# Attention output's operands loaded during the last recurrence leaf, and the last output store awaited one stage later

**Profiler page.** One profiled execution on the slowest core, in us unless ns is written; L12 is line 12 of the kernel. 1 busy time (PEld: TensorE's weight loads), 2 busy tenths in 40 slices (PEclk: granted clock), 3 DMA queues, 4 the chain that ended last, 5 costly groups with the idle time before them and its releaser, 6 DMA issues. The chain is left out here.

```text
span 2642.1 us, 38959 instructions
## 1 busy us (share of the span) xinstructions
PE 2052.0 (78%) x11890; PEld 1410.0 (53%) x11890; DVE 1782.1 (67%) x4427; ACT 1175.3 (44%) x2737; POOL 943.9 (36%) x976
## 2 busy tenths in 40 slices
PE   7999999999367777766666564465799958898994
PEld 4555555554255555555455453354688833466673
DVE  4778877777577777887678776656555518774444
ACT  2555555555355555555455344344233310223442
POOL 1443444444322222222222222210344426345773
PEclk8999999999687887877778786778899979899896
DMA  2656665665346778999999999971422241208975
GB/s 88 123 116 122 124 121 117 124 124 116 99 120 164 191 204 226 234 249 248 252 280 278 278 295 260 295 198 48 164 88 87 87 174 56 66 14 255 288 200 141
DMA packets 637357, 443.50 MB, mean 168 GB/s; under 512 B 290581, under 2 KB 590581, under 8 KB 631925
## 3 DMA queue, kind: packets, MB, share of 16 engines
q1 hardware_dynamic: 522776, 269.31, 39.5%
q0 software_dynamic: 41248, 130.60, 19.0%
q10 hardware_dynamic: 73152, 41.45, 5.3%
HBM read 238.76 MB, written 194.04 MB: 164 GB/s over the span
## 5 line engine op out<-in xcount | busy, mean ns | idle before, releaser
L935 ACT ACTIVATE p_diag_o<-p_ident,p_gd 128x128 f32<-128x128 f32 x1152 | 360.7, 389 | 326.2 <-PE p_ps_o L891 324.7
L387 DVE SCALAR_TENSOR_TENSOR p_y<-p_ps_proj,p_w,p_y 128x508 f32<-128x508 f32 (+2 forms) x576 | 416.0, 741 | 115.3 <-ACT p_y L301 101.8
L891 PE MATMUL p_ps_o<-p_ws,p_diag_o 128*128 128x128 f32 x1792 | 333.5, 347 | 168.3 <-ACT p_diag_o L935 87.1
L891 PEld LDWEIGHTS p_ps_o<-p_ws,p_diag_o 128*128 128x128 f32 x1792 | 292.7, 247 | 236.4 <-DVE p_ws L627 85.6
L237 PE MATMUL p_ps_proj<-p_x,p_w 128*128 128x512 f32 x768 | 343.1, 597 | 2.7 <-ACT p_beta_t L292 2.7
L850 PE MATMUL p_ps_z<-p_turned,p_gcol 112*32 112x128 f32 x3584 | 149.6, 303 | 223.4 <-DMA p_turned<-history 223.1
L201 POOL TENSOR_TENSOR p_kq<-p_y,p_sig 128x512 f32<-128x512 f32 x128 | 162.5, 1274 | 377.7 <-ACT p_sig L312 377.1
L850 PEld LDWEIGHTS p_ps_z<-p_turned,p_gcol 112*32 112x32 f32 x3584 | 97.7, 119 | 286.6 <-DMA p_turned<-history 249.4
L571 DVE TENSOR_TENSOR p_ws<-p_ws,p_dec 128x128 f32<-128x128 f32 (+2 forms) x192 | 119.0, 620 | 183.3 <-PE p_ps_o L891 183.3
L577 DVE SCALAR_TENSOR_TENSOR p_zo<-p_ws,p_gd,p_zo 128x128 f32<-128x128 f32 x768 | 239.2, 346 | 3.4
L237 PEld LDWEIGHTS p_ps_proj<-p_x,p_w 128*128 128x128 f32 x768 | 142.1, 192 | 158.3 <-issue 155.0
(11 more groups left out here) (257 smaller groups left out, 3847.8 us busy)
## 6 DMA issues: line engine op xcount, KB each, us to landing
history<-p_hist SPq DMA_DIRECT2D x18, 2048.0 KB, 14.3
gram<-p_gram SPq DMA_DIRECT2D x64, 512.0 KB
p_w<-in_wguT SPq DMA_DIRECT2D x64, 480.0 KB
history_sums<-p_sums ACTq DMA_DIRECT2D x112, 256.0 KB, 5.2
p_zo<-history_sums POOLq DMA_DIRECT2D x28, 1024.0 KB, 11.7
decays<-p_dec SPq DMA_DIRECT2D x64, 256.0 KB, 2.3
beta_v<-p_bv SPq DMA_DIRECT2D x64, 256.0 KB, 2.5
p_dec<-decays POOLq DMA_DIRECT2D x32, 512.0 KB, 7.7
```

Source lines behind the costliest of these rows:

```text
L387: nc.vector.scalar_tensor_tensor(out=yv[:, :, s:], in0=pv[:, :, 0:T - s], scalar=par[j % 2][:, kind, TAPS - 1 - s:TAPS - s], in1=yv[:, :, ...
L891: nc.tensor.matmul(ps_o[s // 4 % 2][:, s % 4, :], diag_o[p // DO % NDO][:, p % DO, :], rows[:, r, :], start=(s % 4 == 0 and r == 0), stop= ...
L935: last = nc.scalar.activation(diag_o[n % NDO][:, p % DO, :], ident[:], ACT.Copy, scale=gd[g][:, r, s:s + 1])
```

**Timings so far.**

| | us |
|---|---|
| median of 3 runs | 2651.35 |
| lowest, highest | 2638.52, 2655.89 |
| the profiled execution, its own time | 2643.75 |
| its span in the profile | 2642.1 |
| mean granted TensorE clock | 0.867 |

**Computes.**

```python
def step(St, inp):
    kt, qt, vt, at, bt = inp
    Sk = jnp.einsum('bhij,bhj->bhi', St, kt)
    err = Sk - vt
    Sn = at[..., None] * St - (bt[..., None] * err)[..., None] * kt[:, :, None, :]
    ot = jnp.einsum('bhij,bhj->bhi', Sn, qt)
    return (Sn, ot)
_, outs = jax.lax.scan(step, S0, (k, q, v, a, beta))          # over 128 tokens
mu, var = out.mean(-1, keepdims=True), out.var(-1, keepdims=True)
o = (out - mu) * jax.lax.rsqrt(var + 1e-05) * ln_g + ln_b      # per head
g = jax.nn.sigmoid(x @ Wg.T).reshape(Bb, Ss, H, DV)
return (o * g).reshape(Bb, Ss, H * DV) @ Wo.T
# then: x = layernorm(x + that), and the long convolution on it
```

**Patch.** One tensor of 48 KB in each partition, `late`, is allocated around both stages. In the recurrence it is `hist[1]`; once the near rows of the last leaf have landed, SyncE loads `xT`, `wg` and `wo` into it, and the block ends only when they are in. The attention-output stage no longer loads them. The semaphore of group one's output stores moves out of the recurrence as well: GpSimd waits only for group zero's stores before the block ends, and SyncE waits for group one's in the next stage, behind the first loads.

```diff
+def gate_operands(late):
+    xT, wg, wo = (late[:, j * KT * TOK:(j + 1) * KT * TOK] for j in range(3))
+    return (xT.rearrange("p (k t) -> p k t", k=KT), wg.rearrange("p (k c) -> p k c", k=KT),
+            wo.rearrange("p (h n) -> p h n", h=H))
...
 # recurrence
-        hist = [m.sb(f"p2_hist{g}", [P, OLD, DH]) for g in range(GR)]
+        hist = [m.sb("p2_hist0", [P, OLD, DH])[:], late[:].rearrange("p (r i) -> p r i", i=DH)]
...
-        o_out = [m.sem(f"p2_o_out{g}") for g in range(GR)]
+        o_out = [m.sem("p2_o_out0"), last_out]
...
-            for g in range(GR):
-                pool.wait_ge(o_out[g], DMA * NCHUNK)
+            pool.wait_ge(o_out[0], DMA * NCHUNK)
...
 # recurrence, SyncE, behind its loop over the leaves
+            for i in range(2):
+                sp.wait_ge(near_in[i], LEAVES * ZB * DMA)
+            xT_sb, wg, wo = gate_operands(late)
+            sp.dma_start(xT_sb, xT.rearrange("(k p) t -> p k t", p=P)).then_inc(late_in, DMA)
+            sp.dma_start(wg, wgT.rearrange("(k p) c -> p k c", p=P)).then_inc(late_in, DMA)
+            sp.dma_start(wo, woT.rearrange("(h i) n -> i h n", i=DH)).then_inc(late_in, DMA)
+            sp.wait_ge(late_in, 3 * DMA)
...
 # attention_out, SyncE
-            sp.dma_start(xT_sb[:], xT.rearrange("(k p) t -> p k t", p=P)).then_inc(gate_in, DMA)
-            sp.dma_start(wg[:], wgT.rearrange("(k p) c -> p k c", p=P)).then_inc(gate_in, DMA)
             for b in range(PB):
                 sp.dma_start(o[b][:], o_dram[b, :, :, 0:DH].rearrange("h t i -> t h i")).then_inc(o_in[b], DMA)
             sp.dma_start(lg[:], ln_g).then_inc(consts, DMA)
             sp.dma_start(lb[:], ln_b).then_inc(consts, DMA)
-            sp.dma_start(wo[:], woT.rearrange("(h i) n -> i h n", i=DH)).then_inc(consts, DMA)
             for b in range(PB):
                 sp.dma_start(xr[b][:], x[b]).then_inc(x_in[b], DMA)
+            sp.wait_ge(last_out, DMA * NCHUNK)
             with sp.Fori(1, PAIRS) as p:
...
 # attention_out, TensorE and ScalarE
-            pe.wait_ge(gate_in, 2 * DMA)
-            pe.wait_ge(consts, 3 * DMA)
-            act.wait_ge(consts, 3 * DMA)
+            act.wait_ge(consts, 2 * DMA)
```

More of the change, by code:

```diff
@@ L417, in projections, with recurrence @@
     clear(nc, used)
-def recurrence(nc, a_dram, bv_dram, gram_dram, beta_dram, hist_dram, sums_dram, o_dram):
+def gate_operands(late):
+    xT, wg, wo = (late[:, j * KT * TOK:(j + 1) * KT * TOK] for j in range(3))
+    return (xT.rearrange("p (k t) -> p k t", k=KT), wg.rearrange("p (k c) -> p k c", k=KT),
+            wo.rearrange("p (h n) -> p h n", h=H))
+def recurrence(nc, late, last_out, xT, wgT, woT, a_dram, bv_dram, gram_dram, beta_dram, hist_dram, sums_dram, o_dram):
     GR = 2
@@ L470, in recurrence @@
         ps_o = [m.ps(f"p2_ps_o{i}", [P, 4, DH]) for i in range(2)]
+        late_in = m.sem("p2_late_in")
         zo_zero = m.sem("p2_zo_zero")
@@ L1051, with attention_out @@
 MOMENT_STEPS = 7
-def attention_out(nc, x, xT, o_dram, wgT, woT, ln_g, ln_b, x1_dram, x1T_dram):
+def attention_out(nc, late, last_out, x, o_dram, ln_g, ln_b, x1_dram, x1T_dram):
     PB = 2
@@ L1060, in attention_out @@
         m = Pool(nc, ctx)
-        xT_sb = m.sb("p3_xT", [P, KT, TOK])
-        wg = m.sb("p3_wg", [P, KT, H * DH])
-        wo = m.sb("p3_wo", [DH, H, D])
+        xT_sb, wg, wo = gate_operands(late)
         lg, lb = m.sb("p3_lg", [DH, 1]), m.sb("p3_lb", [DH, 1])
@@ L1084, in attention_out @@
         ps_x = [m.ps(f"p3_ps_x{b}", [P, 4, T]) for b in range(PB)]
-        gate_in = m.sem("p3_gate_in")
         consts = m.sem("p3_consts")
@@ L2231, in decoder_layer @@
     projections(nc, i["xT"], i["w_heads"], i["waT"], i["ba"], i["wbT"], i["bb_col"], i["bb_row"], a, bv, gram, beta)
-    recurrence(nc, a, bv, gram, beta, hist, scratch("history_sums", 2, P, 2 * C, DH), o)
-    spent = attention_out(nc, i["x"], i["xT"], o, i["wgT"], i["woT"], i["ln_g"], i["ln_b"], x1, x1T)
+    with ExitStack() as ctx:
+        m = Pool(nc, ctx)
+        late, last_out = m.sb("p2_late", [P, 3 * KT * TOK]), m.sem("p2_last_out")
+        recurrence(nc, late, last_out, i["xT"], i["wgT"], i["woT"], a, bv, gram, beta, hist,
+                   scratch("history_sums", 2, P, 2 * C, DH), o)
+        spent = attention_out(nc, late, last_out, i["x"], o, i["ln_g"], i["ln_b"], x1, x1T)
     with ExitStack() as ctx:
```

**Effect.** Run time stayed within half a per cent, down by 0.41%.

| | us |
|---|---|
| median of 20 runs, before | 2644.01 (2631.77 to 2656.04) |
| median of 20 runs, after | 2632.50 (2619.91 to 2650.20) |
| ratio, 95% interval | 0.9959 (0.9941 to 0.9977) |
| profiled execution, after: own time, span | 2628.68, 2627.1 |

The change makes the kernel faster by 0.41%, which is 10.8 us of 2644 (6.1 to 15.6 by the interval); the two medians themselves lie 11.5 us apart. The executions of either kernel lie over 24 us apart, so everything finer is read in the trace, as intervals between two instructions near the change.

A forecast was written before the change was run, and what follows sets the result against it. Bound first by a serial hand-over, then by TensorE: starting some 5 us earlier with head outputs first in queue shifts work 14.5 us; 2651.35 - 14.5 gives 2636.9. Predicted 2636 us, 8 times in 10 between 2624 and 2648.

The forecast's parts named there:

- the main mechanism: Attention-output stage: with xT, wg and wo loaded in the last leaf, head outputs lead their queue; VectorE starts 14.5 us earlier.
- the whole shift is carried to the end: From the first transposes on, TensorE is 97% busy and later stages are unchanged, so some 14.5 us reach the end.
- stage three can start about 4.5 us after 1840: Hand-over into attention output: without the last store's wait it starts near 1845 instead of 1849.9, some 5 us earlier.
- No wait is added on the path: Last leaf: three loads started near 1810 are in by 1831, before the leaf ends at 1838.
- The rival that TensorE's clock would eat the gain: Attention-output stage: clock 0.84 instead of 1.00 adds 27 us, total about 2664 us; chance of slower 0.03.
- 140 us of TensorE work in this stage: Attention-output stage: TensorE work assumed to grow by 27 us if the granted clock were 0.84 instead of 1.00.

**Why the time came out as forecast, and which step missed.**

The forecast was 2636 us and a gain of 14.5 us; measured were 2632.5 us and 10.8 us (ratio 0.9959, 0.9941 to 0.9977). The direction and the main mechanism held; one step of the path was wrong, another was sized low, and the last, that the whole shift is carried to the end, held only in part. That the time came within 4 us of the forecast is partly luck: the forecast subtracted its gain from 2651.35 us, a median of three runs, and the median of 20 is 7.3 us lower, while the gain was forecast too large.

**Main cause: 4 MB no longer stand in front of the first work of the attention-output stage.** Before, the first statistics came 16.7 us behind the stage's first load, since the head outputs stood behind xT and wg in one queue; after, 5.5 us. That is 11.2 us, and the operands held nothing up where they went: DMA was 9% busy in the last leaf, and the last of the three loads landed 18.2 us after its issue, 10.8 us before the leaf's last copy. With the early loads alone (GpSimd waiting for its last store again) the ratio was 0.9970 (0.9937 to 1.0004), which is 7.9 us but not clear of none; by the trace the path from the last copy to the end of the attention output was 7.8 us shorter. With only the order of the queue changed, head outputs first, the transposes came 6.1 us later: both TensorE's gates and VectorE's statistics need their operands early. This term had been forecast as 9.5 us (14.5 less the 5 of the earlier start: VectorE at 1852, 7 us behind a stage start at 1845); the head outputs took 5.5 us and not 7.

**The failed step: "stage three can start about 4.5 us after 1840".** It took what lies between the store's landing and the first load, 4.5 us, for fixed and said that the 6.1 us of the landing would drop out. Measured from store to first load: 10.6 us before, 9.0 after, so 1.6 us were gained and not 5. What fills the gap is GpSimd's drain, the instruction with which each engine ends a block and behind which the next stage starts. It took 3.65 us when it began behind the landed store (three kernels, each 3.648), and 7.8 us when it began right behind the store's issue (7.814 and 7.825 in two kernels). The 4.5 us were thus mostly this drain, and it grows when the wait in front of it is taken away: from the store's issue to the drain's end it was 10.0 us before (1839.25 to 1849.25, wait and drain) and is 7.9 after (1843.57 to 1851.5, drain alone). Of these 2.1 us another 0.5 went between the drain's end and the first load, 0.6 us before and 1.1 after; the kernels that load early have 1.0 to 1.1 us there behind GpSimd's drain and those that don't 0.6, and why is open. Like for like the moved wait is worth 2.0 us, both alone (10.62 to 8.59) and on top of the loads (11.06 to 9.04). That the drain was the limit is shown by taking the store from GpSimd: issued by SyncE, it let the stage start 2.5 us behind it, and the kernel took 2624.48 us, ratio 0.9936 (0.9904 to 0.9968). With GpSimd's drain begun over 33 us ahead of the last copy as well, the stage started 1.5 us behind the store. GpSimd's drain also shrank to 5.6 us when it issued a last store of half the size. With a store in flight the drain thus ended 1.8 us behind the landing, at 1024 KB and at 512. What GpSimd does in it is open: it isn't only the transfer, as 3.65 us remained behind a landed store and 5.1 us with nothing issued for some 28 us.

The profile invites the miss, since it shows the store on GpSimd as 1.20 us long and no drain among the instructions that count as busy. The Trainium skill, "Perfetto Trace Analysis", section "DMA Instruction — SWDGE (GPSIMD)", says that such a record ends when the last descriptor is written and not when the data has moved. The trace agrees: 1.20 us in the record, 6.1 us from issue to landing.

**What is lost at the end of the last leaf.** The last leaf is the last of the recurrence's 16 steps. Behind VectorE's last solved row TensorE multiplies once more, ScalarE copies the head outputs out of PSUM, and the last store waits for that last copy. These are the last solved row, the 16 matmuls behind it and, before, the last copy, then the window between row and copy, of the kernel before and of the kernel after:

```profile
1834.17 0.35 DVE L627 SCALAR_TENSOR_TENSOR p_w<-p_zo,p_beta,p_w 128x128 f32<-128x128 f32 x1
1834.57 2.05 PE L891 MATMUL p_ps_o<-p_w,p_diag_o 128*128 128x128 f32 x16 [1.67 <-ACT p_diag_o L935]
1837.52 0.59 ACT L974 COPY p_zo<-p_ps_o 128x512 f32<-128x512 f32 x1 [2.97 <-PE p_ps_o L895]
...
1834.17:1837.52 3.35, 2.91 (x18) 2.08 (x18) 1.57 (x2) 0.39 (x2) 0.00 (x0) 1.00 0.00 0
```

```profile
1836.83 0.35 DVE L636 SCALAR_TENSOR_TENSOR p_w<-p_zo,p_beta,p_w 128x128 f32<-128x128 f32 x1
1837.23 2.89 PE L906 MATMUL p_ps_o<-p_w,p_diag_o 128*128 128x128 f32 x16 [1.86 <-DVE p_w L636]
...
1836.83:1841.85 5.02, 4.58 (x18) 3.02 (x18) 1.58 (x2) 0.20 (x2) 0.00 (x0) 0.66 0.00 0
```

From row to copy it was 3.35 us before and 5.02 after (the copy starts at 1841.85): the granted clock in this stretch was 0.66 instead of 1.00, and the same 16 matmuls took 2.89 instead of 2.05 us. "No wait is added on the path" was right, but the path was longer by 1.7 us. This was seen in four of five kernels with the early loads (4.8 to 5.0 us) and in none of three without, which looks like a price of the loads. It isn't shown to be one: with SyncE storing and GpSimd draining early the same stretch took 3.36 us in spite of the loads. That kernel and two of those without the loads had lost more earlier in the same leaf instead (2.6, 2.8 and 4.5 us). Over the leaf as a whole, from its near-row copies to its last copy, the five with the loads took 35.8 to 36.9 us and the three without 34.3, 37.1 and 38.8. Every trace has stretches of this leaf at a granted clock of 0.50 (1.2 GHz), and they fall at different rows.

So the terms up to the statistics are 1.6 + 11.2 - 1.7 = 11.1 us, where the forecast had 5 + 9.5 = 14.5. At the first transposes the trace has 12.0 us, as before the change TensorE's gates had held them back by 0.9 us.

**What is lost behind the transposes.** The forecast let TensorE carry the whole shift from the first transposes to the end. But at the end of the attention output only 8.6 us of the 12.0 are left (10.2 when counted from the last copy, which leaves out the 1.7 us lost ahead of it): from the first transposes to there it was 270.8 us before and 274.2 after. The 8.6 us lie inside the interval of the measured gain (6.1 to 15.6). The last pair of sequences has about half of this. Its 64 projection matmuls, before and after:

```profile
2128.81 14.08 PE L1198 MATMUL p_ps_o<-p_wo,p_y 128*128 128x256 f32 x64 [1.98 <-POOL p_y L1147]
```

```profile
2121.47 15.77 PE L1207 MATMUL p_ps_o<-p_late,p_y 128*128 128x256 f32 x64 [1.98 <-POOL p_y L1157]
```

They ran partly at the lower granted clock after (0.83 over 10 us, 1.00 before); of all eight kernels five took 14.08 us and three 15.77, these three all with the early loads, so that chance isn't excluded as the cause and neither are the loads. The rest went in the first pairs. There TensorE had been held back by its own gates before; after, the gates are done first and it waits for VectorE's normalized rows, 1.9 us in the first pair instead of 0.3; the further pairs' share is not traced to a wait. The kernels without the early loads all took 270.8 us for this stretch, those with them 271.3 to 274.2.

**The rival that TensorE's clock would eat the gain** did not come: the loop had a granted clock of 0.99 after and 1.00 before, with 252.2 us of matmul busy in it instead of 250.8. (The "140 us of TensorE work in this stage" with which this rival was priced are too few: at 0.84 the 250.8 us would grow by an estimated 48 us and not 27.) Most of the shift was carried because TensorE is 94 to 97% busy in the loop.

The spans of the two profiled executions differ by 15.0 us, more than the 8.6 us of this path: the stages behind the attention output, whose code is the same, took 482.1 us instead of 491.2 in them, and the part ahead of the last leaf's near-row copies 2.7 us more. The eight traces have 475.5 to 491.2 us behind the attention output, so such differences come without the change too.

**What to carry to other kernels.**

Read a hand-over between stages to its last instruction before giving a wait a price: list what every engine does at the block's end, drains included, and ask which engine would be last if the wait were gone. Here removing a 6.1 us wait on GpSimd was worth 2.0 us. Moving the store to SyncE, whose drain right behind it took 0.14 us, let GpSimd begin its own drain 4.8 us earlier, counted from the last copy, and was worth 5.2 us more at the statistics; in the total this is not resolved (16.9 us, 8.5 to 25.4, beside 10.8, 6.1 to 15.6). Loads of constant operands belong in the last stretch of the stage before, if DMA is idle there and a buffer is dead; and check both consumers: with the head outputs merely put in front VectorE started 9.9 us sooner and the transposes came 6.1 us later.

**What the runs showed of the hardware.**

- GpSimd's drain at a block's end lasted 3.65 us behind its landed store of 1024 KB (3 traces), 7.81 and 7.83 us behind the issue of one, 5.61 us behind 512 KB, 6.04 us behind eight copies of 64 KB, and 5.12 us when its last transfer had been issued some 28 us before. ScalarE's drain there took 0.61 us and SyncE's 0.01 to 0.14 us, also 0.4 us behind the issue of a 1024 KB store.
- Three loads of 2048 KB beside a busy leaf ran at 411 GB/s, and the leaf's solve on VectorE, near-row issue to last solved row, took 30.92 us with them and 30.94 without (in three further traces, one with and two without, 33.5 to 35.5 us).
- 1024 KB of head outputs were in 5.5 us behind the stage's first issue with no store under way (6.9 us in the kernel with the loads alone, which isn't explained) and 7.9 us beside a 1024 KB store; with GpSimd's drain begun early as well it was 8.6 us, so that of the 1.0 us that this saved in the hand-over only 0.3 us arrived at VectorE.
